# Scores behind the first Q product in steps 8 to 55 of a fused cross-attention and adapter kernel

**Profiler page.** One profiled execution on the slowest core, in us unless ns is written; L12 is line 12 of the kernel. 1 busy time (PEld: TensorE's weight loads), 2 busy tenths in 40 slices (PEclk: granted clock), 3 DMA queues, 4 the chain that ended last, 5 costly groups with the idle time before them and its releaser, 6 DMA issues.

```text
span 826.0 us, 12667 instructions
## 1 busy us (share of the span) xinstructions
PE 819.4 (99%) x4198; PEld 698.1 (85%) x4198; DVE 591.0 (72%) x982; ACT 386.7 (47%) x957; POOL 264.5 (32%) x239
## 2 busy tenths in 40 slices
PE   9999999999999999999999999999999999999998
PEld 7888888888888888888888888888888888888997
DVE  6865835845857787777777777767776777688873
ACT  5643633542552355845444544454445444473221
POOL 0000000000000002955555555555555555352221
PEclk9999999999999999999999999999999999999999
DMA  8446546748976446476766666667656655750331
GB/s 307 182 153 207 171 153 212 214 153 183 225 262 190 145 159 232 142 234 187 208 204 185 183 209 204 179 192 210 205 168 203 208 169 173 236 191 1 80 113 64
DMA packets 126464, 150.67 MB, mean 182 GB/s; under 512 B 13120, under 2 KB 80576, under 8 KB 126144
## 3 DMA queue, kind: packets, MB, share of 16 engines
q1 hardware_dynamic: 126400, 149.87, 59.3%
HBM read 97.91 MB, written 51.91 MB: 181 GB/s over the span
## 4 chain that ended last, share of the span: by engine, by line
PE 98%; DMA 1%; issue 0%; SPq 0%; ACT 0%; DVEq 0%; DVE 0%
PE ps L1324 18%; PE ps L1326 18%; PE ps L1325 18%; PE ps L1466 7%; PE ps L1468 7%; PE ps L1467 7%; PE ps L1432 7%; PE ps L1377 7%; PE ps L1517 1%; PE ps L1516 1%; PE ps L1515 1%; PE ps L1562 1%; PE ps L1561 1%; PE ps L1560 1%; PE ps L1335 1%; PE ps L1333 1%
## 5 line engine op out<-in xcount | busy, mean ns | idle before, releaser
L639 ACT ACTIVATE part<-ps 128x512 f32<-128x512 f32 x138 | 82.6, 598 | 294.7 <-PE ps L1326 294.7
L545 POOL TENSOR_TENSOR probs<-probs,row_scale 128x512 f32<-128x512 f32 x64 | 67.5, 1055 | 183.0 <-DVE row_scale L1160 182.8
L545 POOL TENSOR_TENSOR bias_mask<-room,mask_neg 128x512 f32<-128x512 f32 x64 | 74.3, 1162 | 123.1 <-DMA room<-bias 123.1
L1466 PE MATMUL ps<-wo_hi,at_hi 128*128 128x512 f32 x256 | 102.4, 400 | 0.0
L790 ACT ACTIVATE probs<-probs,neg_max 128x128 f32<-128x128 f32 x256 | 99.1, 391 | 3.2 <-DVE neg_max L1143 3.1
L1468 PE MATMUL ps<-wo_hi,at_lo 128*128 128x512 f32 x256 | 100.2, 391 | 0.0
L1467 PE MATMUL ps<-wo_lo,at_hi 128*128 128x512 f32 x256 | 99.6, 389 | 0.0
L1102 DVE TENSOR_TENSOR resid<-ps,resid 128x512 f32<-128x512 f32 x128 | 84.9, 684 | 18.5 <-PE ps L1468 18.4
L1324 PE MATMUL ps<-wide_hi,kw_hi 128*128 128x512 f32 x224 | 96.5, 431 | 0.0
L1326 PE MATMUL ps<-wide_hi,kw_lo 128*128 128x512 f32 x224 | 87.9, 392 | 0.0
L1325 PE MATMUL ps<-wide_lo,kw_hi 128*128 128x512 f32 x224 | 87.5, 391 | 0.0
(11 more groups left out here) (137 smaller groups left out, 1697.5 us busy)
## 6 DMA issues: line engine op xcount, KB each, us to landing
k_room<-stage SPq DMA_DIRECT2D x64, 256.0 KB, 2.2
v_room<-stage SPq DMA_DIRECT2D x64, 256.0 KB, 2.6
room<-k_room SPq DMA_DIRECT2D x64, 256.0 KB, 2.9
room<-v_room SPq DMA_DIRECT2D x64, 256.0 KB, 3.4
turn_room<-blocks_t SPq DMA_DIRECT2D x248, 64.0 KB, 1.8
probs_t<-turn_room SPq DMA_DIRECT2D x62, 256.0 KB, 3.9
kraw<-wqk SPq DMA_DIRECT2D x30, 512.0 KB, 5.0
room<-wv SPq DMA_DIRECT2D x16, 512.0 KB, 5.9
```

The lines of the kernel that those rows point to most:

```text
L545: return nc.gpsimd.tensor_tensor(o, a, b, op)
L639: return nc.scalar.activation(o, i, ACT.Copy)
L1466: pe.matmul(ps_o[i][:, :], ah, wh, start=(h == 0), stop=False)
```

**Timings so far.**

| | us |
|---|---|
| time, median of 3 (lowest to highest) | 826.46 (826.29 to 827.05) |
| the profiled execution: its own time, its span | 827.87, 826.0 |
| TensorE matmul busy (share of span) | 819.4 (99%) |
| TensorE weight load busy | 698.1 (85%) |
| VectorE / ScalarE / GpSimd busy | 591.0 / 386.7 / 264.5 (72 / 47 / 32%) |
| granted TensorE clock, mean share of full speed | 0.999 |
| chain of waits that ended last: TensorE's share | 98% |

**Reference program.**

```python
# x, ctx: (8, 128, 512); 32 heads of 128; mask hides context tokens
def xattn(h, ctx):                                  # h = layernorm(x)
    q = (rmsnorm(h, ln_weight) @ w_q.T).reshape(8, 128, 32, 128)
    k, v = ((ctx @ w.T).reshape(8, 128, 32, 128) for w in (w_k, w_v))
    s = where(mask, einsum('bqhd,bkhd->bhqk', q, k) + position_bias, -inf)
    p = where(mask, softmax(s), 0)
    return h + einsum('bhqk,bkhd->bqhd', p, v).reshape(8, 128, 4096) @ w_out.T
def ffn(y):                                         # y = layernorm(x)
    r = y @ W.T + b
    w = softmax(sum((y @ Wq.T) * (y @ Wk.T), per expert) / sqrt(32))   # 8 experts
    return r + einsum('bse,bser,eor->bso', w, y @ A.T, Bm)             # rank 16
x = x + xattn(layernorm(x), ctx);  x = x + ffn(layernorm(x))
```

**Change tried.** In steps 8 to 55 the scores are put behind the first Q product, directly ahead of PV. The first two K loads of the attention are issued one spill earlier. In the last batch row of the feed-forward layer the transpose of the routed activations is put ahead of the last adapter but one, and VectorE's low part of it ahead of the result before the last.

```diff
--- before.py
+++ after.py
@@ -32,6 +32,8 @@
 PER_CHUNK = H // CHUNKS
 HEADS_HALF = PER_CHUNK // 2
 LAG = 3
+
+NEAR = 8
 
 HEAD_TURNS = 3
 TAIL_TURNS = BLOCKS - 5
@@ -443,15 +445,16 @@
                     sp.dma_start(resid[:, bs, :], x[bs].rearrange("b p d -> p b d")).then_inc(x_in[half], 16)
                 if n < Q0 - 1:
                     spill(n + 1, 0)
+                else:
+
+                    for cell in range(4):
+                        sp.wait_ge(spilled[0][cell], 16)
+                    sp.wait_ge(x_lo_done, 1)
+                    sp.wait_ge(x_summed, 1)
+                    load_k(0)
+                    load_k(1)
                 spill(n, 3)
 
-
-            for cell in range(4):
-                sp.wait_ge(spilled[0][cell], 16)
-            sp.wait_ge(x_lo_done, 1)
-            sp.wait_ge(x_summed, 1)
-            load_k(0)
-            load_k(1)
             sp.wait_ge(x_summed, 4)
             load_bias(0)
             load_bias(1)
@@ -1267,9 +1270,10 @@
                     op0=ALU.mult, op1=ALU.mult).then_inc(u_done, 1)
                 if b == 0:
                     add_output(BLOCKS - 1)
+                if b == B - 1:
+                    u_low(b)
                 if b > 0:
                     result(b - 1)
-            u_low(B - 1)
             for part in range(2):
                 result(B - 1, part, slice(D // 2 * part, D // 2 * (part + 1)))
 
@@ -1471,16 +1475,22 @@
             for s in range(BLOCKS):
                 g, j = s // NB, s % NB
                 n = Q0 + 1 + g
-                if s > 0:
+                if NEAR <= s < NB * (G - 2):
+
+                    product(n, (1, 6, 7, 4)[j])
                     scores(s)
-                if s == 2:
-                    turn_probs(0)
-                if n < UNITS:
-                    product(n, (1, 6, 7, 4)[j])
-                if s in (3, 4):
-                    turn_probs(s - 2)
-                if s >= LAG:
                     probs_v(s - LAG)
+                else:
+                    if s > 0:
+                        scores(s)
+                    if s == 2:
+                        turn_probs(0)
+                    if n < UNITS:
+                        product(n, (1, 6, 7, 4)[j])
+                    if s in (3, 4):
+                        turn_probs(s - 2)
+                    if s >= LAG:
+                        probs_v(s - LAG)
                 if n < UNITS and j != 2:
                     product(n, (2, 5, 0, 3)[j])
                 if s >= LAG + 2:
@@ -1561,14 +1571,15 @@
                     pe.matmul(ps_w[b % 2][:, :], yh, fw_lo[:, c, :], start=False, stop=False)
                     m = pe.matmul(ps_w[b % 2][:, :], yl, fw_hi[:, c, :], start=False, stop=False)
                 m.then_inc(w_done, 1)
+                if b == B - 1:
+                    pe.wait_ge(u_done, b + 1)
+                    pe.wait_ge(ut_lo, b)
+                    pe.transpose(ps_ut[:, 0:P], u_sb[b % 2], ident[:, :]).then_inc(ut_done, 1)
                 if b > 0 and b != B - 2:
                     add_adapters(b - 1)
                 if b == 0:
                     output(BLOCKS - 1)
-            b = B - 1
-            pe.wait_ge(u_done, b + 1)
-            pe.transpose(ps_ut[:, 0:P], u_sb[b % 2], ident[:, :]).then_inc(ut_done, 1)
-            add_adapters(b)
+            add_adapters(B - 1)
 
 
 def kernel(x, ctx_4096, mask_BxSxS2_bk0, L0_xattn_position_bias, L0_xattn_ln_weight, L0_xattn_w_q,
```

**Estimate beforehand.** The prediction took TensorE to bound the kernel (819.4 us busy in a span of 826.0). Its sum was 826.5 - 0.4 (the end) - a guessed 0.4 (the join) = 825.7 us, 8 times in 10 between 824.3 and 826.8.

**Effect.** About level: a run takes 0.14% less time than it did.

The kernel takes 825.6 us after the change (median of 22 executions, 824.13 to 826.55) beside 826.53 us before (22, 824.98 to 827.71). The ratio of after to before is 0.9986, with a 95% interval of 0.998 to 0.9991: faster, by 0.7 to 1.7 us. The two medians differ by 0.93 us, the ratio stands for 1.2.

The account below looks back on a forecast made before the run.

Parts of the forecast that it names:

- A change within 0.2%: Whole kernel: time after within 0.2% of before, chance 0.72, beside faster by over 0.2% 0.2 and slower 0.08.
- TensorE bounds the changed stretch, and only its own sequence counts: The 48 steps: TensorE busy 819.4 of 826.0 us; moving work pays only if its sequence becomes cheaper or a wait appears.
- Joining scores and PV saves nothing that single rows resolve, and a guessed 0.4 us: 48 steps: 2.01 us apart against 2.02 side by side; one change-over fewer per step, a guessed 0.4 us in all.
- The scores come 1.4 us later in the step and no matmul waits for it: Behind the join: scores six intervals of 0.23 later; exponentials start as before, only VectorE's transpose and its transfer slip.
- The strongest way to be slower: In each of 12 groups of four steps half the 1.4 us shift returns as wait: 8 us, 834 us; slower 0.08.
- The end gives 0.4 us, the wait for the copy behind the transpose: Last batch row: the last adapter but one goes between moved transpose and copy, removing TensorE's 0.4 us wait.
- The earlier K loads give 0: Start of the attention: the earlier K loads act only once and are given 0 us.

Follow-up runs that it names:

- the joined order alone: Only the new TensorE order in steps 8 to 55, K loads and end as before, against the kernel before: 826.54 us, ratio 0.9997.
- the scores in two halves: Kernel before with the scores of steps 8 to 55 cut in two around half of the first Q product: 827.43 us, ratio 1.0005.

**Why the prediction was nearly right.**

The kernel became faster by 0.14% (0.09 to 0.2%), because three small parts came off TensorE's chain: 0.64 us from putting the scores directly ahead of PV in 48 steps, about 0.45 from the earlier transpose at the end, 0.17 to 0.26 from the earlier K loads, about 1.3 us together. The measured difference is 1.2 us by the ratio (0.7 to 1.7) and 0.9 by the medians. A change within 0.2% was the outcome given the best chance, and it came. That the forecast of 825.7 us lies 0.1 from the measured 825.6 is in part luck: its terms added to 0.8 us, half of that a guess, and each was smaller than its part.

- **TensorE bounds the changed stretch, and only its own sequence counts: right.** In the 280 us of the trace between 400 and 680 it is busy for 280.00 in every kernel. These rows are the kernel before, the joined order alone, and the scores in two halves (stretch, its length, then busy us and instructions of TensorE, its weight loads, VectorE, ScalarE, GpSimd; granted clock, DMA share, GB/s):

```profile
400.00:680.00 280.00, 280.00 (x1554) 242.26 (x1553) 208.88 (x363) 135.90 (x431) 158.20 (x142) 1.00 0.64 194
```

```profile
400.00:680.00 280.00, 280.00 (x1557) 242.75 (x1556) 199.08 (x362) 138.92 (x431) 158.37 (x144) 1.00 0.65 194
```

```profile
400.00:680.00 280.00, 280.00 (x1551) 241.89 (x1550) 207.82 (x362) 135.64 (x430) 157.59 (x143) 1.00 0.64 193
```

  The busy time is full in all three, at the same clock, although their steps differ by 13 ns either way. The number of instructions that fit in (1554, 1557, 1551) is no sharp measure either, as it also depends on where the stretch cuts a step: the full change, with the same steps as the joined order alone, has 1562. The Trainium skill says in Perfetto Trace Analysis, Identifying the Most-Contended Engine, that matmul busy time is no good measure of how close a kernel is to the roofline, because matmuls are pipelined. The trace agrees in so far as 280.00 stands there three times, for kernels whose steps differ in length.

- **Joining scores and PV saves nothing that single rows resolve, and a guessed 0.4 us: mis-sized, 0.64.** The prediction compared the time from the first fp32 pass to the second product matmul behind the group: 2.01 us for two groups apart against 2.02 side by side. The joined step shows 2.02 again. The saving is 13 ns a step, about the hundredth of a microsecond in which the rows are written. Over a long stretch it is plain: from the scores of step 7 to those of step 56 it is 340.73 us before and 340.09 with the joined order, alone or with the rest; with the scores cut in two around half of a product, one change-over more, it is 341.37. The mean of some 30 long steps (those with two Q products) of each trace shows the place. Eight score passes and the six product matmuls behind them took 0.810 + 0.313 + 0.234 + 0.230 + 3 x 0.227 = 2.27 us. In the joined step the eight passes take 0.890 us up to PV and six product matmuls that do not follow fp32 work 0.227 each, 2.25 us. Up to the second product matmul, where the comparison ended, the two orders are equal in the mean too (2.02 us). Most of the saving stands in the two intervals behind it, 0.234 and 0.230 us where an ordinary one is 0.227, and the comparison left these out.

- **The scores come 1.4 us later in the step and no matmul waits for it: right.** ScalarE's exponentials start when they did, seen from PV: 1.58 us after it before (509.10 behind 507.52), 1.64 after (507.06 behind 505.42). What moved is VectorE's idle time. Its largest waits between 400 and 680, before:

```profile
DVE at_lo L877 <- ACT at_hi L639: 26.0, 30, 0.9
...
DVE probs L1140 <- PE ps L1377: 4.0, 20, 0.2
```

  and after:

```profile
DVE probs L1143 <- PE ps L1381: 51.5, 41, 1.6
```

  VectorE now waits 51.5 us for the scores instead of 4.0, no longer for the attention copy, and TensorE waits for nothing in these steps. The strongest way to be slower, half of the shift coming back as a wait in each of 12 groups of four steps (8 us), left no trace. VectorE also became 10 us less busy in this stretch (208.88 us before, 199.08 with the joined order), mostly in one operation, before and after (busy us, mean ns of one):

```profile
L877 DVE TENSOR_TENSOR wo_lo<-room,wo_hi 128x1024 fp32r<-128x1024 f32 x10 | 19.8, 1982 | 0.0
```

```profile
L880 DVE TENSOR_TENSOR wo_lo<-room,wo_hi 128x1024 fp32r<-128x1024 f32 x10 | 13.1, 1310 | 0.0
```

  Why it takes less is not shown. It gave the kernel nothing, as TensorE was busy throughout.

- **The end gives 0.4 us, the wait for the copy behind the transpose: right in size, by two terms that it left out.** With the end moved alone, the last adapter matmul comes 0.62 us earlier behind the last product (1.51 us instead of 2.13), more than the 0.4 us wait: the next matmul started 0.63 us behind the transpose (821.33 to 821.96) and now starts 0.02 behind it (819.47 to 819.49), so the time of the transpose itself is covered too. About 0.2 us is lost again between VectorE's last result and the end of the span. The end of the span gains 0.42 (5.17 instead of 5.59); in the full change 0.47.

- **The earlier K loads give 0: mis-sized, 0.17 to 0.26.** With the loads moved alone, the first scores follow the last product after 0.23 us instead of 0.47 and start without delay; up to the scores of step 1 it is 6.65 us instead of 6.91 (6.82 in the kernel without the moved loads where it was shortest). The gap of a quarter of a microsecond ahead of these scores stood in the trace of before, and the prediction gave it no term.

The rest of the 2.9 us between the two profiled spans is not shown to be the change's. 0.61 arises ahead of the first scores. In six kernels that stretch ends between 319.79 and 320.92 us, in no relation to the parts of the change that they have; TensorE's wait for the first context data (1.0 us before, none after) varies there too, but does not by itself give the order. 0.95 arises at the first PV whose probabilities were turned through memory, a wait of 1.0 us before and none after. In three kernels that each had one part of the change it was 0.5, 0.4 and 0.2, and with the scores in two halves, which has no part of it, none. That this wait varies from execution to execution fits these numbers; what sets it stays open, and no run tests it.

**What to carry to other kernels.**

On an engine that never idles, a saving of a hundredth of a microsecond per step cannot be read from single rows. Measure from one instruction to the same instruction many steps on, in both traces, and divide. Put matmuls of one type side by side where their inputs allow it, but expect little: 13 ns for each change-over saved was 0.08% here. Split a difference of two profiled spans by stretches before believing it: more than half of this one (1.56 of 2.9 us) arose at the start and at one wait, where kernels without the change vary as much.

**What the runs showed of the hardware.**

A change-over from fp32 to fp32r matmuls and back costs 13 ns in these steps: 48 saved gave 0.64 us, 48 added cost 0.64 us. It is so cheap because the slow first product matmul behind fp32 passes (0.31 us to the next start, where 0.227 is usual) is nearly offset by the quick one at the last pass: a group alone starts the product 0.81 us after its first pass, while eight passes followed by more fp32 take 0.89. Behind PV and that first matmul the intervals lie between 0.223 and 0.237 us, 0.231 in the mean, for about ten starts before they are back at 0.227; behind the scores alone it is about two (0.234, 0.230). Why these differ is not shown. The trace has 0.227 us between matmuls of 512 columns in fp32r at a granted clock of 1.00, each with its own weights. In TensorE: Matmul & The Clock Gate, Back-to-back issue gap, the Trainium skill says that in a stream with a weight load for every matmul both set the spacing, and gives about 131 ns for 512 columns. The trace does not agree with that figure, and the measurement decides.
